# A gated cross-attention block on eight cores: padded first products, the second attention in the first one's order, one-hots in float32r, held loads and paired exponentials

## The chip, the cores and the metric

The kernel runs on the 8 cores of one Trainium2 chip, two dies of four cores each. Each core works on one of eight batch entries; no core waits for another. Every core has five engines with instruction streams of their own: PE (TensorE, matrix products into the eight banks of PSUM), DVE (VectorE), ACT (ScalarE), POOL (GpSimd) and SP (SyncE, which here only issues loads and stores). They meet through semaphores. The metric is the device time of the slowest core, in microseconds; lower is better.

## The reference

For each batch entry there are 256 tokens `x` of width 256 and 256 context rows. Four steps follow each other, all in float32, each on the layer norm of what stands so far:

```python
x = x + tanh(g_xattn[0]) * L0_xattn(layernorm(x), ctx, ctx, mask, Wq, bq, Wk, bk, Wv, bv)
x = x + tanh(g_ffn[0])   * L0_ffn(layernorm(x), gate_w, w_gate, w_up, w_down)
x = x + tanh(g_xattn[1]) * L1_xattn(layernorm(x), ctx, ctx)
x = x + tanh(g_ffn[1])   * L1_ffn(layernorm(x), w_shared_in, w_shared_out, w1_shared, w2, w_gate, gate_bias)
```

- `L0_xattn`: queries, keys and values by projections with biases, 16 heads of width 16, scores / 4, keys with mask 0 lowered by 10000, softmax, values.
- `L0_ffn`: softmax over 8 experts, and each expert takes the 64 tokens that want it most (`top_k` over the tokens), computes `silu(x w_gate) * (x w_up)` with 1024 hidden columns, then `w_down`, times the gate value, and adds the rows back at their tokens.
- `L1_xattn`: no projections, 16 heads, causal.
- `L1_ffn`: a shared SwiGLU, and a dense mixture of 8 experts of which the two best count for a token.

## The kernel before, in words

The program is written by hand, engine by engine: each engine has a function (`@block.tensor` and so on) that issues its instructions in the order of the source, and each instruction stands behind the waits written ahead of it. No scheduler moves anything. What an engine waits for holds up everything behind it on that engine. Tokens lie in two tiles of 128 rows (`t`), features in two parts of 128 (`d`).

**The front.** SP issues the loads of x, wk, ctxT, wq, wv, ctx, the gate weights and then the ring of expert weights (`gu_s`, four slots of 2 MB; `wd_s`, five slots of 1 MB) one after the other. ACT issues three small loads (mask, biases, `vectors`). PE begins with 7 products of zeros (`keep_warm`, line 716: 128x512 in bfloat16, results unused), which the program also puts into stretches where PE would stand idle. Then come L885 (a row of ones times the row `vectors`, so that all partitions get its numbers) and L888 (the key mask spread by a row); both use one row of PE's 128. Then come the projections of keys (L857) and queries (L868), the turned tokens (L723), and the first scores (L730).

**An attention** (`scores`, `turn_maxima`, `values`, `turn_output`; `layer` is 0 or 1). For each pair `p` of heads PE computes scores with queries as rows (L730); DVE takes the negative row maxima (`maxima`; L495 in the first, L498 and L499 in the second attention); when four heads have theirs, PE turns them (L804) and DVE adds them to the turned queries (`subtract_maxima`, L505). Only then does PE compute the scores with keys as rows (L737), from which ACT takes the exponentials (L379). Then PE multiplies by the values (L825), ACT or DVE copies the result (`o_t`, L387 or L510), PE turns it (L837), and DVE divides and adds (`add_output`). `B_HEADS` says in which order heads get their key-rowed scores, `B_BANKS` in which PSUM bank, `OUT` where the turned output lies and `OUT_FREE` after how many exponentials. In the second attention the causal mask is laid into the bank by products with -1e30 ahead of the scores (`hide_later_keys` L741, `hide_earlier_queries` L745).

**The expert feed-forward.** DVE picks 64 tokens per expert by eight rounds of top-8 on the turned gate values, counts their places and makes the one-hots `onehot` (token by expert and place). PE gathers the tokens by a product of `xn2` with the one-hots (`gather`, L972), for the first two experts, and after the first gate and up products for the other six. POOL multiplies the one-hots by the gate values (`gated`, L343), PE turns these (`turn_gates`, L980), ACT copies them (`gated_t`). Then, for 8 chunks `j` (four pairs of experts, two halves of the hidden width): `gate_or_up` (L995), ACT's silu (L429), DVE's product (L633), `turn_hidden` (L1006), `go_down` (L1019), and per pair `scatter` (L1026), which multiplies `gated_t` by the pair's result and adds up in one bank. SP reloads a slot of the ring when `up_ps` or `down_ps` says that it was used; w2 and the weights of the last step go into used slots (L267, L270).

**After it**, ACT splits the last step's weights into a high part in float32r and POOL makes the low part (L450, L349; 14 pieces), so that a float32 product becomes three float32r products (`hidden` L1120, `product` L1099). On ACT the 14 pieces stand ahead of `take_q(1, g)` (L366), which hands the second attention its turned queries (L1066).

## Time and profile before

| | us |
|---|---|
| median of 3 runs | 190.84 |
| the three runs | 191.6, 190.84, 175.24 |
| the profiled execution | 175.25 |
| its span, slowest core (core 0) | 173.5 |
| PE busy | 156.4 (90%) |
| DVE busy | 73.2 (42%) |
| ACT busy | 52.2 (30%) |
| POOL busy | 29.3 (17%) |
| loads | 30.88 MB, mean 178 GB/s |

A busy PE is occupied, not at its peak. Starts are counted from the span's first instruction. A float32 product shows as two PE instructions, a float32r or bfloat16 product and a float32 transpose as one.
### The profile page before, as it was taken

The page shows a single profiled execution, that of the slowest core. Times are in us where ns is not written, and L with a number is a line of the kernel's source. Part 1 is how long each engine was busy: PE and PEld are TensorE (multiplying, and loading weights), DVE is VectorE, ACT ScalarE, POOL GpSimd, SP SyncE. Part 2 cuts the span into 40 slices and gives each one's busy share as a digit, 9 for nine tenths or more (in the row PEclk, how much of TensorE's full clock was granted, in tenths as well). Part 3 has the DMA queues.
Part 4 walks back from the last instruction along what each step waited for, and adds up shares of the span by engine and source line. Part 5 has one row for each costly group of instructions (what it writes and reads, how often), then busy time and mean ns, then how long its engine had stood idle before and what let it go on. Part 6 is the DMA issues. An engine that isn't in the chain of part 4 may idle for free.

```text
span 173.5 us, 2772 instructions; the slowest of 8 cores (171.5 to 173.5 us)
## 1 busy us (share of the span) xinstructions
PE 156.4 (90%) x1094; PEld 88.8 (51%) x1094; DVE 73.2 (42%) x187; ACT 52.2 (30%) x105; POOL 29.3 (17%) x50
## 2 busy tenths in 40 slices
PE   7999989886769899999999999987999986999992
PEld 2386746452323435434444444552666663498882
DVE  6434646625469801302102102105474435426884
ACT  2301163543030004220220220399213556236000
POOL 4670000000200040000000000002999700200000
PEclk9999999999987999999999999999999999999999
DMA  6899999999910005999899999860000000000000
GB/s 130 282 285 315 236 387 361 298 329 327 321 68 0 4 0 208 291 327 317 317 336 304 342 346 357 317 234 0 2 4 0 4 0 4 0 0 2 4 30 30
DMA packets 4337, 30.88 MB, mean 178 GB/s; under 512 B 666, under 2 KB 932, under 8 KB 2148
## 3 DMA queue, kind: packets, MB, share of 16 engines
q1 hardware_dynamic: 4304, 30.69, 54.7%
q8 instruction: 9, 0.15, 0.4%
q14 instruction: 4, 0.03, 0.1%
q10 hardware_dynamic: 20, 0.01, 0.0%
HBM read 30.43 MB, written 0.26 MB: 177 GB/s over the span
## 4 chain that ended last, share of the span: by engine, by line
PE 75%; DVE 13%; ACT 4%; issue 3%; DMA 2%; POOL 1%; ACTq 1%; POOLq 0%; DVEq 0%
PE ps L995 16%; PE ps L1019 8%; PE ps L730 7%; PE ps L1099 7%; PE ps L1120 4%; PE ps L716 3%; PE ps L857 3%; PE ps L737 3%; PE ps L1006 3%; PE ps L825 3%; PE ps L1026 2%; PE ps L868 2%; ACT probs L379 2%; PE ps L972 2%; DVE top L609 2%
## 5 line engine op out<-in xcount | busy, mean ns | idle before, releaser
L716 PE MATMUL ps<-zerosb 128*128 128x512 bf16 x89 | 27.4, 429 | 4.1 <-DVE zerosb L533 1.0
L995 PE MATMUL ps<-gu_s,qk 128*64 128x512 f32 x128 | 30.5, 600 | 0.0
L379 ACT ACTIVATE probs<-ps 128x512 f32<-128x512 f32 (+1 forms) x32 | 15.2, 547 | 20.4 <-PE ps L737 20.4
L633 DVE TENSOR_TENSOR probs<-probs,ps 128x512 f32<-128x512 f32 x8 | 5.5, 688 | 34.2 <-PE ps L995 32.7
L294 POOL TENSOR_SCALAR rs<-mv 128x2 f32<-128x2 f32 x4 | 0.8, 192 | 101.4 <-DVE mv L480 101.4
L716 PEld LDWEIGHTS ps<-zerosb 128*128 128x128 bf16 x89 | 8.1, 105 | 18.0 <-issue 4.3
L1019 PE MATMUL ps<-wd_s,probs 128*64 128x256 f32 x128 | 15.2, 382 | 0.0
L995 PEld LDWEIGHTS ps<-gu_s,qk 128*64 128x64 f32 x128 | 8.3, 136 | 12.4 <-issue 11.7
L429 ACT ACTIVATE probs<-ps 128x512 f32<-128x512 f32 x8 | 4.8, 598 | 32.0 <-PE ps L995 32.0
L349 POOL TENSOR_TENSOR w_lo<-w_s,w_hi 128x512 fp32r<-128x512 f32 x10 | 12.3, 1265 | 0.9 <-DVE q_nat L485 0.9
L1019 PEld LDWEIGHTS ps<-wd_s,probs 128*64 128x64 f32 x128 | 8.9, 137 | 6.7 <-issue 3.1
L495 DVE TENSOR_REDUCE minus_max<-ps 128x4 f32<-128x1024 f32 x8 | 9.7, 1223 | 4.6 <-PE ps L730 4.6
L730 PE MATMUL ps<-qk 32*128 32x256 f32 x64 | 7.9, 399 | 1.4 <-ACT qk L363 0.6
L737 PE MATMUL ps<-qk 32*128 32x256 f32 x64 | 7.7, 397 | 0.7 <-DVE qk L505 0.7
L825 PE MATMUL ps<-probs,v_aug 128*32 128x256 f32 (+1 forms) x128 | 7.7, 358 | 0.4 <-DVE qk L505 0.4
L702 DVE SCALAR_TENSOR_TENSOR xn<-ps,wd,xn 128x256 f32<-128x256 f32 x14 | 6.8, 484 | 1.1 <-PE ps L1099 0.3
L730 PEld LDWEIGHTS ps<-qk 32*128 32x128 f32 x64 | 5.0, 184 | 4.0 <-ACT qk L363 1.6
L730 PE MATMUL ps<-k_t,qk 32*128 32x128 f32 (+1 forms) x64 | 6.5, 348 | 0.0
L505 DVE TENSOR_TENSOR qk<-qk,ps 128x256 f32<-128x256 f32 x8 | 3.4, 419 | 7.4 <-PE ps L804 7.4
L1006 PEld LDWEIGHTS ps<-ident,probs 128*128 128x128 f32 x32 | 3.4, 141 | 6.0 <-issue 4.9
L1099 PE MATMUL ps<-w_hi,hid_hi 128*128 128x512 f32 x16 | 6.3, 391 | 0.0
L1099 PE MATMUL ps<-w_lo,hid_hi 128*128 128x512 f32 x16 | 6.3, 391 | 0.0
(196 smaller groups left out, 241.2 us busy)
## 6 DMA issues: line engine op xcount, KB each, us to landing
gu_s<-in_gate_up SPq DMA_DIRECT2D x8, 2048.0 KB, 16.6
wd_s<-in_down SPq DMA_DIRECT2D x8, 1024.0 KB, 18.4
w_s<-in_w SPq DMA_DIRECT2D x1, 2048.0 KB, 12.7
wsi_s<-in_ws_in SPq DMA_DIRECT2D x1, 512.0 KB, 9.4
w_s<-in_w1s SPq DMA_DIRECT2D x1, 512.0 KB, 9.8
xs<-in_x SPq DMA_DIRECT2D x1, 256.0 KB, 3.0
wk_s<-in_wk SPq DMA_DIRECT2D x1, 256.0 KB, 3.2
ctxT_s<-in_ctxT SPq DMA_DIRECT2D x1, 256.0 KB, 5.5
```

Source lines behind the costliest of these rows:

```text
L349: pool.tensor_tensor(part_of[LO], raw, part_of[HI], ALU.subtract).then_inc(w_lo, 1)
L379: act.activation(probs[g % 2][:, h, 0:width], bank(B_BANKS[layer][m])[:, 0:width], ACT.Exp).then_inc(a["p_ok"], 1)
L495: dve.tensor_reduce(m[:, :, h:h + 2, MAX_ROW], ps[:, b:b + 2, :].rearrange("p b (t k) -> p t b k", t=TT), AX, ALU.max, negate=True).then_i ...
L716: pe.matmul(bank(b).rearrange("p (a b) -> p a b", a=4), zerosb[:], bcast(zerosb[:], 1, 4), start=True, stop=True, skip_group_check=True)
L730: return pe.matmul(bank(n % GH)[:, k0:k1], q_t[j:j + HW, g, t * P:(t + 1) * P], k_t[layer][j:j + HW, g, 0:k1 - k0], start=(layer == 0), st ...
L737: return pe.matmul(bank(B_BANKS[layer][m])[:, t * S:t * S + S - lo], k_t[layer][j:j + HW, g, t * P:(t + 1) * P], q_t[j:j + HW, g, lo:S], s ...
L825: last = pe.matmul(bank(VM)[32 * hh:32 * hh + 32, lo:S], v_aug[layer][:, t, GH * g + hh, :], probs[g % 2][:, hh, t * S:t * S + S - lo], st ...
L995: last = pe.matmul(bank(banks[j % 2])[64 * e:64 * e + 64, :], xin[:, d, 2 * pair + e, :], gu_s[j % GU_SLOTS][:, w, e, d, :], start=(d == 0 ...
L1006: last = pe.transpose(bank(HT[j % 2])[:, i * P:(i + 1) * P], h_s[:, j % 2, i * P:(i + 1) * P], ident[:])
L1019: last = pe.matmul(bank(DOWN)[64 * e:64 * e + 64, 0:D], hT_s[:, j % 2, i, 64 * e:64 * e + 64], wd_s[j % WD_SLOTS][:, e, i, :], start=(c == ...
L1099: last = pe.matmul(dst, stationary(a, k), moving(b, k), start=(k == 0 and i == 0), stop=(k == inner - 1 and i == len(PART_PRODUCTS) - 1))
L1120: last = pe.matmul(bank(HIDDEN_BANKS[i][k])[:, c * S:(c + 1) * S], w[a][:, d, lo:lo + P], xn3_p[b][:, d, :], start=(n == 0 and d == 0), st ...
```

## The change

Six edits, by place:

- **Held loads.** SP waits until wq is there before it issues wv and all that follows.
- **Padded first products.** `ones_row`, `vectors`, `mask_row` and `maskf` are set to zero on all 128 partitions by DVE, and L885 and L888 (L926 and L929 now) multiply all 128 rows. ACT's load of `vectors` waits for that memset.
- **One-hots in float32r.** The one-hots are written as float32r and no longer multiplied by the gate values. `xn2` is split into a high and a low float32r part (ACT and POOL), and a gather is two products. The one-hots themselves are turned, by products with a float32r identity (`turn_hots`). New products (`find_gates`) find the gate value of each gathered row, DVE brings it into a column (`gate_of`), and `take_pair` multiplies a pair's result by it and splits it into two float32r parts; a scatter is four float32r products.
- **Second attention's order.** It takes the heads in natural order in the banks of the first attention; the calls of `scores` and their neighbours are in another order, DVE subtracts the maxima sooner, and the masks are laid before the wait for the subtracted queries.
- **Paired exponentials.** From the eleventh head on (`PAIRED`), in both attentions, one instruction takes two heads that lie in neighbouring banks.
- **Memory.** The new tiles lie where tiles of finished stages were.

```diff
-B_HEADS = (tuple(range(NH)), (2, 3, 0, 1, 6, 7, 4, 5, 8, 9, 10, 11, 12, 13, 14, 15))
-B_BANKS = ((4, 5, 6, 4, 5, 6, 4, 5, 6, 4, 5, 0, 1, 2, 6, 3), (4, 5, 6, 4, 5, 6, 4, 5, 6, 0, 1, 5, 2, 3, 6, 0))
+B_HEADS = (tuple(range(NH)), tuple(range(NH)))
+B_BANKS = ((4, 5, 6, 4, 5, 6, 4, 5, 6, 4, 0, 1, 5, 6, 2, 3),) * 2
+PAIRED = 10
...
             sp.dma_start(wq_s[:], wq).then_inc(loaded["wq"], 16)
+            sp.wait_ge(loaded["wq"], 16)
             sp.dma_start(wv_s[:], wv).then_inc(loaded["wv"], 16)
...
-                    act.activation(probs[g % 2][:, h, 0:width], bank(B_BANKS[layer][m])[:, 0:width], ACT.Exp).then_inc(a["p_ok"], 1)
+                    b, n = B_BANKS[layer][m], 1 + (m >= PAIRED)
+                    act.activation(probs[g % 2][:, h:h + n, 0:width], ps[:, b:b + n, 0:width], ACT.Exp).then_inc(a["p_ok"], n)
...
+            act.wait_ge(vectors_zero, 1)
             act.dma_start(vectors[0:1, :], vector).then_inc(loaded["vectors"], 16)
...
+            act.activation(xn2_p[HI][:], xn2[:], ACT.Copy).then_inc(xn2_hi_ok, 1)
+            act.activation(ident_r[:], ident[:], ACT.Copy).then_inc(ident_r_ok, 1)
...
-                pool.tensor_tensor(gated[:, t, :, :], onehot[:, t, :, :], bcast(lg[:, t, :], 2, CAP), ALU.mult).then_inc(gated_ok, 1)
+            pool.tensor_tensor(xn2_p[LO][:], xn2[:], xn2_p[HI][:], ALU.subtract).then_inc(xn2_lo_ok, 1)
...
+            def take_pair(pair):
+
+                dve.tensor_scalar(y_p[HI][:, pair % 2, :], bank(DOWN)[:, 0:D], gate_of[:, pair:pair + 1], None, ALU.mult).then_inc(y_ok, 1)
+                dve.wait_ge(y_ok, 2 * pair + 1)
+                dve.scalar_tensor_tensor(out=y_p[LO][:, pair % 2, :], in0=bank(DOWN)[:, 0:D], scalar=gate_of[:, pair:pair + 1],
+                                         in1=y_p[HI][:, pair % 2, :], op0=ALU.mult, op1=ALU.subtract).then_inc(y_ok, 1)
...
+                for n in heads * layer:
+                    for t in range(TT):
+                        hide_later_keys(n, t)
+                for m in keyed:
+                    bank_is_free(layer, m)
+                    for t in range(TT * layer):
+                        hide_earlier_queries(m, t)
                 for m in keyed:
                     pe.wait_ge(a["qm_ok"], B_HEADS[layer][m] // GH + 1)
-                    bank_is_free(layer, m)
...
-            pe.matmul(bank(3)[:, 0:4 + NE1 + D], ones_row[0:1, :], vectors[0:1, :], start=True, stop=True).then_inc(vectors_ps, 1)
+            pe.matmul(bank(3)[:, 0:4 + NE1 + D], ones_row[:], vectors[:], start=True, stop=True).then_inc(vectors_ps, 1)
...
+                        for part in (HI, LO):
+                            last = pe.matmul(bank(GATHER[d])[:, e0 * CAP:e1_ * CAP], xn2_p[part][:, t, d * P:(d + 1) * P],
+                                             onehot[:, t, e0:e1_, :].rearrange("p e s -> p (e s)"), start=(t == 0 and part == HI),
+                                             stop=(t == TT - 1 and part == LO))
...
+                        last = pe.matmul(bank(GATES[t])[:, q * P:(q + 1) * P], pair_of(t, q), ident_r[:], start=True, stop=True)
...
+            def find_gates():
+
+                pe.wait_ge(lg_p_ok, 1)
+                for q in range(NPAIR):
+                    for t in range(TT):
+                        last = pe.matmul(bank(4)[:, 2 * NE * q:2 * NE * (q + 1)], pair_of(t, q), lg_p[:, t, :, :].rearrange("p h e -> p (h e)"),
+                                         start=(t == 0), stop=(t == TT - 1))
...
+                for part in (HI, LO):
+                    pe.wait_ge(y_ok, 2 * pair + part + 1)
+                    for t in range(TT):
+                        last = pe.matmul(bank(SCATTER)[:, t * D:(t + 1) * D], hot_t[:, t, pair, :], y_p[part][:, pair % 2, :],
+                                         start=False, stop=(pair == NPAIR - 1 and part == LO), skip_group_check=True)
...
-            scores(1, (3,), ())
-            scores(1, (4,), (0, 1), 1)
-            scores(1, (5,), (2, 3), 2)
+            keep_warm(2, 6)
+            scores(1, (3,), (0, 1))
+            scores(1, (4,), (2, 3), 1)
             turn_maxima(1, 1)
...
-            scores(1, (), (8, 9, 10, 11))
             turn_maxima(1, 3)
+            scores(1, (), (10, 11, 12, 13))
             turn_output(1, 1)
-            scores(1, (), (12, 13, 14, 15))
+            scores(1, (), (14, 15))
```

How this moves instructions, at three places. **DVE in the second attention**, from the first maxima on (`minus_max` the negative maxima of a pair of heads, `qk` the turned queries). Before:

```order
L498 TENSOR_REDUCE minus_max<-ps 128x2 [waits a_ps_1]
L499 TENSOR_REDUCE minus_max<-ps 128x2
L498 TENSOR_REDUCE minus_max<-ps 128x2 [waits a_ps_1]
L499 TENSOR_REDUCE minus_max<-ps 128x2
L498 TENSOR_REDUCE minus_max<-ps 128x2 [waits a_ps_1]
L499 TENSOR_REDUCE minus_max<-ps 128x2
L505 TENSOR_TENSOR qk<-qk,ps 128x256 [waits mm_ps_1]
```

With the change:

```order
L511 TENSOR_REDUCE minus_max<-ps 128x2 [waits a_ps_1]
L512 TENSOR_REDUCE minus_max<-ps 128x2
L511 TENSOR_REDUCE minus_max<-ps 128x2 [waits a_ps_1]
L512 TENSOR_REDUCE minus_max<-ps 128x2
L518 TENSOR_TENSOR qk<-qk,ps 128x256 [waits mm_ps_1]
L511 TENSOR_REDUCE minus_max<-ps 128x2 [waits a_ps_1]
L512 TENSOR_REDUCE minus_max<-ps 128x2
```

The first subtraction now stands ahead of the third pair's maxima.

**PE in the second attention**, the call with the first key-rowed scores (`causal_q`, `causal_k` the masks). Before:

```order
L716 MATMUL ps<-zerosb 128x512 [waits mx_ok_1,q_ok_1]
L741 MATMUL ps<-causal_q,identb 128x128 [waits qm_ok_1]
L741 MATMUL ps<-causal_q,identb 128x128
L745 MATMUL ps<-causal_k,identb 128x128 x2
L741 MATMUL ps<-causal_q,identb 128x128 x2
L745 MATMUL ps<-causal_k,identb 128x128 x2
L730 MATMUL ps<-k_t,qk 128x128 x2
L737 MATMUL ps<-qk,k_t 128x256 x2
```

With the change:

```order
L756 MATMUL ps<-zerosb 128x512 x2
L781 MATMUL ps<-causal_q,identb 128x128 [waits mx_ok_1,q_ok_1]
L781 MATMUL ps<-causal_q,identb 128x128 x3
L785 MATMUL ps<-causal_k,identb 128x128 x4
L770 MATMUL ps<-k_t,qk 128x128 [waits qm_ok_1]
L770 MATMUL ps<-k_t,qk 128x128
L777 MATMUL ps<-qk,k_t 128x256 x2
```

All eight mask products now run before the wait for the subtracted queries (`qm_ok_1`).

**PE in the feed-forward**, from the first gate products to the second chunk (`probs` held the one-hots). Before:

```order
L995 MATMUL ps<-gu_s,qk 64x512 x8
L972 MATMUL ps<-probs,xn 128x384 x4
L980 MATMUL ps<-ident,probs 128x128 x8
L995 MATMUL ps<-gu_s,qk 64x512 x4
L1006 MATMUL ps<-ident,probs 128x128 x4
```

With the change:

```order
L1049 MATMUL ps<-gu_s,qk 64x512 x8
L1014 MATMUL ps<-onehot,xn_hi 128x384
L1014 MATMUL ps<-onehot,xn_lo 128x384
...
L1034 MATMUL ps<-lg_p,onehot 128x16 x8
L1026 MATMUL ps<-ident_r,onehot 128x128 x8
L1049 MATMUL ps<-gu_s,qk 64x512 x4
L1062 MATMUL ps<-ident,probs 128x128 x4
```

Four float32 products became eight in float32r (the dots stand for three more such pairs), and eight products of 16 columns came in between.

## Rows read from the trace of the kernel before

**Rows 1.** Spans and mean granted clock of the cores.
```profile
core 0: 173.5 us, clock 0.990
core 7: 171.5 us, clock 0.979
```
**Rows 2.** Timeline of PE, core 0: start, length, line, tiles, rows*columns, count.
```profile
4.72 1.26 PE L885 MATMUL ps<-vectors,ones_row 1*128 1x268 f32 x2 [0.30 <-DMA vectors<-in_vector]
...
8.02 2.08 PE L857 MATMUL ps<-ctxT_s,wk_w 128*128 128x256 f32 x4
...
13.80 1.03 PE L857 MATMUL ps<-ctxT_s,wk_w 128*128 128x256 f32 x4
14.79 1.15 PE L730 MATMUL ps<-qk 32*128 32x256 f32 x16
```
**Rows 3.** Timeline of PE, core 7.
```profile
5.15 0.71 PE L885 MATMUL ps<-vectors,ones_row 1*128 1x268 f32 x2
...
12.76 1.15 PE L730 MATMUL ps<-qk 32*128 32x256 f32 x16
```
**Rows 4.** Windows of PE, core 7: stretch, length, busy (instructions), clock, DMA share, GB/s.
```profile
8.00:9.00 1.00, 1.00 (x5) 0.50 1.00 319
```
**Rows 5.** Timeline of PE, core 3, with the idle time and its releaser.
```profile
7.44 2.08 PE L857 MATMUL ps<-ctxT_s,wk_w 128*128 128x256 f32 x4 [1.32 <-DMA ctxT_s<-in_ctxT]
```
**Rows 6.** Load issues: destination, queue, count, KB each, us to landing.
```profile
w_s<-in_w SPq DMA_DIRECT2D x1, 2048.0 KB, 12.7
...
ctxT_s<-in_ctxT SPq DMA_DIRECT2D x1, 256.0 KB, 5.5
```
**Rows 7.** Timeline of DVE, core 0: the first normalization.
```profile
5.92 0.73 DVE L485 TENSOR_SCALAR xn<-xs,mv,rs 128x256 f32<-128x256 f32 x2 [0.69 <-POOL rs L295]
```
**Rows 8.** Chain of waits, core 0: start, length, line, instructions.
```profile
64.62 2.78 PE ps L972 x8
...
85.01 1.06 PE ps L1026 x4
...
154.37 0.79 PE ps L1108 x8
155.16 2.96 PE ps L1120 x24
```
**Rows 9.** The page: DMA busy share in tenths, 40 slices of 4.34 us.
```profile
DMA  6899999999910005999899999860000000000000
```
**Rows 10.** Timeline of SP's queue, core 0.
```profile
64.66 0.33 SPq L262 DMA_DIRECT2D gu_s<-in_gate_up  x1
...
101.00 0.33 SPq L267 DMA_DIRECT2D w_s<-in_w  x1
```
**Rows 11.** Timeline of ACT, core 0: the split and the queries.
```profile
114.60 4.25 ACT L450 ACTIVATE w_hi<-w_s 128x512 fp32r<-128x512 f32 x8
...
121.89 1.21 ACT L366 ACTIVATE qk<-ps 128x256 f32<-128x256 f32 x4 [0.35 <-PE ps L1066]
```
**Rows 12.** Chain of waits, core 0, second attention.
```profile
126.37 0.37 PE ps L804 x2
...
134.21 0.79 PE ps L825 x16
...
138.91 0.91 PE ps L737 x16
...
145.26 0.39 ACT o_t L387
```
**Rows 13.** Timeline of all engines, core 0, second attention.
```profile
127.36 0.41 DVE L505 TENSOR_TENSOR qk<-qk,ps 128x256 f32<-128x256 f32 x1
...
129.54 0.87 ACT L379 ACTIVATE probs<-ps 128x384 f32<-128x384 f32 x2 [6.44 <-PE ps L737]
```
**Rows 14.** Windows, core 0: length, busy of PE, PEld, DVE, ACT, POOL, clock, DMA.
```profile
48.00:52.00 4.00, 2.28 (x10) 0.84 (x10) 2.80 (x12) 1.70 (x3) 0.00 (x0) 0.87 0.14 59
116.00:120.00 4.00, 2.51 (x11) 1.10 (x10) 2.08 (x6) 4.00 (x9) 0.30 (x2) 1.00 0.03 12
```

More of the change, by code:

```diff
@@ L140, in build_program @@
         minus_max = [sb(f"minus_max{i}", [P, TT, GH, HW]) for i in range(2)]
-        probs = [sb(f"probs{i}", [P, GH, TT * S]) for i in range(2)]
+        with ExitStack() as probs_0:
+            probs0 = sb("probs0", [P, GH, TT * S], F32, probs_0)
+        onehot, hot_t = sb("onehot", [P, TT, NE, CAP], F32R), sb("hot_t", [P, TT, NPAIR, P], F32R)
+        probs = [probs0, sb("probs1", [P, GH, TT * S])]
         o_t = sb("o_t", [P, NG, S])
@@ L372, in exponentials @@
                     g, h = divmod(n, GH)
+                    if m >= PAIRED and m % 2 == 1:
+                        continue
                     act.wait_ge(a["b_ps"], m + 1)
@@ L622, in _ @@
                                       ALU.is_equal).then_inc(hot_ok, 1)
-            dve.tensor_scalar(lg[:], lg[:], tg[:, 2:3], None, ALU.mult).then_inc(scale_ok, 1)
+            chain.then(dve.tensor_scalar(lg_p[:, :, HI, :], lg[:], tg[:, 2:3], None, ALU.mult))
+            dve.scalar_tensor_tensor(out=lg_p[:, :, LO, :], in0=lg[:], scalar=tg[:, 2:3], in1=lg_p[:, :, HI, :],
+                                     op0=ALU.mult, op1=ALU.subtract).then_inc(lg_p_ok, 1)
             for k, (e0, e1_) in enumerate(((0, 2), (2, NE))):
@@ L627, in _ @@
                    .then_inc(xin_ok1, 1)
+            dve.wait_ge(gates_ps, 1)
+            for h in range(2):
+                found = bank(4)[64 * h:64 * h + 64, 0:NPAIR * (2 * NE + 2)].rearrange("p (q r) -> p r q", q=NPAIR)
+                chain.then(dve.tensor_copy(gate_of[64 * h:64 * h + 64, :], found[:, h, :]))
+                dve.tensor_tensor(gate_of[64 * h:64 * h + 64, :], gate_of[64 * h:64 * h + 64, :], found[:, NE + h, :], ALU.add)\
+                   .then_inc(gates_ok, 1)
+            def take_pair(pair):
[3 more added lines that the diff above has]
+                                         in1=y_p[HI][:, pair % 2, :], op0=ALU.mult, op1=ALU.subtract).then_inc(y_ok, 1)
             for j in range(CHUNKS):
@@ L649, in _ @@
             norm(2, lambda t: q_nat[:, t, :, 0:W])
-            for p in range(PAIRS):
+            maxima(1, 0)
+            maxima(1, 1)
+            subtract_maxima(1, 0)
+            maxima(1, 2)
+            maxima(1, 3)
+            subtract_maxima(1, 1)
+            for p in (4, 5):
                 maxima(1, p)
-                if p % 2 == 0 and p > 0:
-                    subtract_maxima(1, p // 2 - 1)
-            subtract_maxima(1, NG - 1)
+            subtract_maxima(1, 2)
+            for p in (6, 7):
+                maxima(1, p)
+            subtract_maxima(1, 3)
             attention_output(1)
@@ L765, in scores @@
                         pe.wait_ge(a["mx_ok"], p - 1)
+                heads = [2 * p + i for p in pairs for i in range(2)]
                 if keyed:
@@ L1004, in turn_hidden @@
                     pe.wait_ge(xin_ok0, 2)
+                else:
+                    pe.wait_ge(gates_ok, 2)
                 for i in range(IT):
@@ L1023, in scatter @@
             def scatter(pair):
-                pe.wait_ge(y_ok, pair + 1)
-                for t in range(TT):
-                    last = pe.matmul(bank(SCATTER)[:, t * D:(t + 1) * D], gated_t[:, t, pair, :], y_s[:, pair % 2, :],
-                                     start=False, stop=(pair == NPAIR - 1), skip_group_check=True)
+                for part in (HI, LO):
[3 more added lines that the diff above has]
+                                         start=False, stop=(pair == NPAIR - 1 and part == LO), skip_group_check=True)
                 last.then_inc(scat_ps, 1)
             keep_warm(WARM, GATE[0])
+            pe.wait_ge(xn2_hi_ok, 1)
+            pe.wait_ge(xn2_lo_ok, 1)
             gather(0, 2, 0)
```

99 lines of the change are left out of this document (51 added, 48 removed).

## The prediction

> **What bounds the kernel now.** I read the spans of the cores first: the time is that of the slowest, core 0 with 173.5 us, while core 7 needs 171.5 [rows 1]. The chain of waits puts 75% of the span on PE, so I look for what makes PE late and for what PE waits on. The PE timeline of the first 16 us says where the cores part: the first score products (line 730) start at 14.79 us on core 0 [rows 2] and at 12.76 on core 7 [rows 3]. 173.5 - 14.79 is 158.7, and 171.5 - 12.76 is 158.7 too. So what core 0 loses ahead of its first scores goes straight into the time, and a gain there does as well.
>
> On core 0 four instructions of 256 columns take 2.08 us at 8.02 and 1.03 at 13.80 [rows 2]: PE ran at the lower level, 1.2 GHz, until some 13 us. Core 7 had been at the higher level early, since its product L885 takes 0.71 [rows 3] against 1.26 [rows 2]; then it fell, and stands at 0.50 in 8 to 9 us with PE busy throughout [rows 4]. What lay between were the products of one row (L885, L888) and a wait. I read this as: products that use 1 of 128 rows don't hold the clock up.
>
> In the expert feed-forward PE has no gap: its chain rows follow each other, and the loads run at a full DMA share from slice 15 to slice 26, counted from 0 [rows 9]. Line 262's load of a freed slot at 64.66 opens that stream, and w2 is issued at 101.00 [rows 10] and lands 12.7 us later [rows 6], at 113.7. ACT then begins to split the weights at 114.60 and comes to the queries of the second attention at 121.89, having idled 0.35 [rows 11]. In the second attention no engine is full: score calls, exponentials and maxima wait for each other.
>
> **The change part by part.** The sum is made against the profiled execution, 175.25 us with a span of 173.5. The median of the three runs shown, 190.84, lies 15.6 above it; the lowest of them is 175.24.
>
> *Front: padded products, held loads.* L885 and L888 now use 128 rows; their columns, and so their price at one clock, stay. If the clock is up by 8.0, the five groups from 8.02 to 14.79 (6.77 us) take 0.99 each (13.80 to 14.79) for the four of 256 columns and about 0.43 for the four transposes, an estimate of half of what is left of 6.77: 4.4, so 2.4 saved. Bounds: nothing, if the clock rises where it did; with the clock up at 4.7, half of 4.72 to 8.02 more, 1.6, so 4.0. The slowest of eight cores counts, so I take 2.4, not the upper end. A core that is fast early waits for ctxT, as core 3 did at 7.44 [rows 5]: ctxT needs 5.5 us [rows 6] beside the loads queued behind it. Those loads (wv and all after) now wait for wq, SP's queue stands still until then, and ctxT and wq share the engines with nothing else. What is late next: the whole prefetch of weights, by some 3 us; it ends in slice 11 (48 us, [rows 9]) and its last slots are wanted after 64.66, so this costs nothing. ACT's load of the vectors waits for one small memset on DVE, which ends before ACT comes to it. DVE's four new memsets push the first normalization, 5.92 to 6.65 [rows 7], by less than 1 us; its reader stands behind L857, after 9.8 on core 0 and about 8.2 with the clock up. Nothing.
>
> *One-hots in float32r.* One float32 product is two instructions; a float32r product is one, and 24 of 256 columns take 2.96, 0.123 each [rows 8]. First gather: 8 instructions as before, nothing. Second gather: 2.78 [rows 8] becomes 8 x 0.123 x 384/256 = 1.48, so -1.3. New gate products, 8 of 16 columns: bounds 0.099 (L1108, 0.79/8, 8 columns) and 0.123 [rows 8]; I take 0.1, the nearer in columns: +0.8. The 8 turned one-hots cost about what the transposes did, as both hang on their weight loads. The scatter: 1.06 [rows 8] becomes 4 x 0.123 = 0.49, so -0.57, three times in the stream: -1.7. After the last down product DVE makes y in two instructions of about 0.42 (a 128x256 tile, [rows 13]), the second beside the first half of the scatter: -0.57 + 0.42, -0.1. POOL's and ACT's new splits of xn2 lie beside the top-k rounds. Together -2.3, of which 2.2 lies ahead of ACT's split. No row has float32r under 256 columns: bounds are the 0.123 above and four passes, an estimate of 0.123 x 2 for 128 columns; the latter adds 1.0 in the first gather and 1.0 in the turned one-hots. I take the first, from the only float32r rows.
>
> *What the loads give back.* The stream runs at full share, so it lands no sooner after 64.66 than now: w2 at 113.7. ACT would start its split at 114.60 - 2.2 = 112.4 and waits 1.3; less the idle 0.35, the queries come about 1.0 late. Bounds: 0 (w2 lands sooner because it is asked for sooner) and 2.0 (the stream takes 1 us more when all cores ask at once). Feed-forward net: -2.3 + 1.0 = -1.3.
>
> *Second attention's order.* The first subtraction stood behind the third pair's maxima: its turned maxima were there at 126.74 [rows 12], it ran at 127.36 [rows 13]. It now comes first (-0.6), and eight mask products run before the wait for it (-0.2): the first exponentials move from 129.54 [rows 13] to 128.7. Then new waits: the third turning of maxima uses the bank of the first values and stands behind exponentials 6 and 7 (0.87, [rows 13]) and the copy (0.39, [rows 12]) with only 0.79 of values [rows 12] as cover: +0.46. The first turned output waits for exponentials 8 and 9: +0.3. The last score call holds two heads instead of four, half of 0.91 [rows 12] less before the values: -0.45. Sum: -0.5. Bounds -1.2 (no new wait) and +0.6 (the -0.45 and the -0.6 gone).
>
> *Paired exponentials.* Two of 384 columns take 0.87 [rows 13]; one of 768 saves at most one start and its readers need both heads anyway. Nothing, in either attention.
>
> Sum: -2.4 - 1.3 - 0.5 = -4.2, so 175.25 - 4.2 = **171.0 us**.
>
> **Rivals.** *The clock does not rise earlier* (0.15): 175.25 - 1.3 - 0.5 = 173.5. For it: rows of zeros may not count, and PE was occupied from 4.72 on without a long gap [rows 2] and yet slow. Against it: the warm-up products are zeros too, and they raised core 7. The Trainium skill, "TensorE: Matmul & The Clock Gate", Part 1, says that the gate follows how busy the array has lately been; by that rule, taken as time occupied, padding would change nothing and 173.5 would be the time. The trace does not agree with it in this form: occupied stretches of one-row products neither raised the clock [rows 2] nor held it [rows 4].
>
> *The loads give nothing back* (0.20): 170.0. For it: w2 would be asked for 2 us sooner. Against it: the DMA share is full [rows 9].
>
> *The second attention gains nothing or loses* (0.15): 171.6 to 172.1, by the bound above. For it: two new waits of PE behind ACT.
>
> *float32r under 256 columns takes four passes* (0.06): +2.0, of which the turned one-hots' part hides behind the late loads: 172.1.
>
> *The clock falls in the second attention* (0.04), the other side: fewer warm products and a 1 us wait for the queries. This attention spans about 26 us (121 to 147); at half clock its products take twice as long, an estimate of +10 or more: 181. It decides from 8.4 us at the lower level on, where the 4.2 gained are lost. Against it: the clock fell where PE was busy 2.28 of 4 us, not at 2.51 of 4 [rows 14], and the stretch in question stays above.
>
> **The numbers.** The forecast has 0.40. The range leaves out the 181 and the far ends: low 168.5 (front 4.0, feed-forward 2.0 with 0.3 given back, second attention 0.75), high 173.8 (no earlier clock, feed-forward 1.3, second attention 0.15). 2% of 175.25 is 3.5, about what a measurement of this kernel can tell from no change: faster means under 171.75. The forecast mostly and the rival without late loads lie below, the others above or astride: faster 0.62, same 0.33, slower 0.05.
>
> **What would show it.** Front: L885's successors at 1.0 instead of 2.1 on every core, first scores near 12.4 on the slowest, no core at 0.50 between 8 and 11. One-hots: second gather near 1.5, scatters near 0.5, one instruction a product. Loads: ACT's split starting behind a DMA and the queries behind ACT. Second attention: first exponential 0.8 sooner after the query transposes, last values 0.5 sooner. It is wrong if first scores still start after 14, if the split waits for nothing, or if a stretch of 0.50 stands in the second attention.

## The result, and the profile after

The changed kernel took 172.78 and 172.87 us, the kernel before on the same chip 175.24 and 175.45: a ratio of 0.986 [0.981, 0.990], 1.4% less, where 2.4% were forecast. Two more executions of each ran with the clock lowered on one die (186 and 191 us) and are left out, with which the medians would be 179.41 and 183.14, and the kernels `again`, `thin`, `nohold` and `fill` below ran on a chip whose granted clock stood at 0.81 for stretches of the feed-forward, so that their times are not used. On two other chips the change gave 172.08 against 175.4 (0.981 [0.979, 0.983]) and 172.52 against 175.47 (0.984 [0.980, 0.987]): 2.5 to 3.3 us in all, of the 4.2 forecast.

The spans of the changed kernel, core by core:

```profile
core 0: 169.1 us, clock 0.987
core 1: 171.0 us, clock 0.978
core 5: 169.0 us, clock 0.978
core 7: 170.9 us, clock 0.978
```

Six of the eight cores stand between 169.0 and 169.4, 3.5 to 3.9 below the typical core of before (its median is 172.9), and cores 1 and 7 set the time. What makes them late is seen at two places. The first is the front. PE on core 0 (start, length, line, tiles, rows*columns, count, and in brackets the idle time before it and what ended it), to be held against [rows 2]:

```profile
6.96 1.13 PE L898 MATMUL ps<-ctxT_s,wk_w 128*128 128x256 f32 x4 [0.92 <-DMA ctxT_s<-in_ctxT]
...
11.61 1.15 PE L770 MATMUL ps<-qk 32*128 32x256 f32 x16
```

and on core 1:

```profile
4.79 1.26 PE L926 MATMUL ps<-vectors,ones_row 128*128 128x268 f32 x2 [0.37 <-DMA vectors<-in_vector]
...
7.55 1.91 PE L898 MATMUL ps<-ctxT_s,wk_w 128*128 128x256 f32 x4
...
12.78 1.15 PE L770 MATMUL ps<-qk 32*128 32x256 f32 x16
```

Four instructions of 256 columns take 1.13 on core 0, so its clock was up when they began, and 1.91 on core 1. First scores start at 10.78 to 11.89 on six cores and at 12.78 and 12.67 on cores 1 and 7; before, they started at 12.76 to 14.79.

The second place is ahead of the second attention. Windows of 3 and 4 us (length, busy time of PE, PEld, DVE, ACT and POOL, granted clock, DMA share, GB/s), first core 0, then core 1:

```profile
112.00:116.00 4.00, 2.59 (x10) 1.02 (x10) 2.52 (x7) 4.00 (x8) 0.65 (x2) 1.00 0.00 0
```

```profile
112.00:116.00 4.00, 2.61 (x15) 1.09 (x11) 2.44 (x6) 4.00 (x9) 0.00 (x0) 0.98 0.29 115
116.00:119.00 3.00, 2.93 (x9) 1.12 (x9) 0.93 (x4) 2.63 (x6) 1.72 (x3) 0.50 0.00 0
```

Core 1 goes to the lower level, 1.2 GHz, for 3.4 us; cores 5 and 7 do the same, and core 0, about as busy before it, does not. In the one profile of the kernel before, none of the eight cores fell there. In this stretch PE has little but warm-up products (L756) while DVE normalizes, and then turns the queries (L1126). Core 1, PE, and under it ACT taking the queries:

```profile
115.24 3.74 PE L756 MATMUL ps<-zerosb 128*128 128x512 bf16 x9 [0.78 <-DVE xs L677]
118.78 1.26 PE L1126 MATMUL ps<-ident,q_nat 128*128 128x128 f32 x8
...
119.43 1.21 ACT L373 ACTIVATE qk<-ps 128x256 f32<-128x256 f32 x4 [0.80 <-PE ps L1126]
```

The nine warm-up products, three of them queued for each of three waits, run at half speed and have not ended when the normalized queries are there (DVE's L498 ends at 118.01). They hold the turns up: from the feed-forward's last sum to the turns it is 4.28 us on core 1 and 3.58 on core 0, so a fall costs 0.70. On core 0 ACT shows what [rows 11] and [rows 13] showed before:

```profile
110.29 4.25 ACT L463 ACTIVATE w_hi<-w_s 128x512 fp32r<-128x512 f32 x8
...
117.54 1.21 ACT L373 ACTIVATE qk<-ps 128x256 f32<-128x256 f32 x4 [0.30 <-PE ps L1126]
124.22 0.87 ACT L389 ACTIVATE probs<-ps 128x384 f32<-128x384 f32 x2 [5.47 <-PE ps L777]
```

In the feed-forward, the chain of waits on core 0 (start, length, line, instructions), against [rows 8]:

```profile
61.41 1.61 PE ps L1014 x8
63.02 0.79 PE ps L1034 x8
...
81.48 0.67 PE ps L1083 x4
...
104.85 1.89 PE ps L1049 x8
...
106.83 0.70 DVE probs L664
...
107.58 0.66 PE ps L1062 x4
108.24 3.63 PE ps L1075 x32
```

The second gather, 2.78, is now 1.61; the new products that find the gate values (L1034) cost 0.79; a scatter within the stream, 1.06, is now 0.67. The third scatter has vanished from the chain: it begins at about 106.7, and PE then waits for DVE. The same place in the chain of the kernel before:

```profile
111.03 1.06 PE ps L1026 x4
112.09 0.45 PE ps L1006 x4
112.54 3.63 PE ps L1019 x32
```

From the end of the chunk's last gate-or-up products (L995, now L1049) to the start of the down products (L1019, now L1075) it was 1.51 (111.03 to 112.54) and is 1.50 (106.74 to 108.24). The slower scatter had been covering a wait for ACT's silu and DVE's product.

Every stage, then, in us:

| stage | forecast | core 0 to core 0 | slowest to slowest (0 to 1) |
|---|---|---|---|
| span's start to the first scores | -2.4 | -3.18 | -2.01 |
| to the queries (107.10 before) | -1.3 | -1.17 | -0.45 |
| queries to the first exponential (7.65 before) | -0.8 | -0.97 | -0.97 |
| from there to the last sum of the attention (17.49 before) | +0.3 | +0.46 | +0.46 |
| from there to the end of the span | 0 | +0.47 | +0.48 |
| sum | -4.2 | -4.4 | -2.5 |

### The profile page after: what moved, and what is told of

Read it like the earlier page. It is cut to its first block, busy times and chain, and to the rows that moved or that the text cites. A ratio compares the mean times of both kernels' runs of the same rounds, so it can differ in the third digit from the quotient of the medians.

```text
span 171.0 us, 2785 instructions; the slowest of 8 cores (169.0 to 171.0 us)
## 1 busy us (share of the span) xinstructions
PE 153.8 (90%) x1101; PEld 89.4 (52%) x1101; DVE 76.8 (45%) x199; ACT 52.7 (31%) x101; POOL 28.5 (17%) x49
## 4 chain that ended last, share of the span: by engine, by line
PE 68%; DVE 20%; issue 3%; ACT 3%; DMA 2%; POOL 1%; ACTq 0%; POOLq 0%; DVEq 0%
PE ps L1049 16%; PE ps L1075 8%; PE ps L770 7%; PE ps L756 5%; DVE xn L742 5%; PE ps L1181 4%; PE ps L777 3%; PE ps L1062 3%; PE ps L898 3%; PE ps L866 2%; PE ps L909 2%; DVE top L626 2%; DMA vectors<-in_vector 2%; PE ps L878 2%; PE ps L845 2%
## 5 line engine op out<-in xcount | busy, mean ns | idle before, releaser
L756 PE MATMUL ps<-zerosb 128*128 128x512 bf16 x88 | 28.7, 448 | 3.6 <-DVE zerosb L546 1.0
L1049 PE MATMUL ps<-gu_s,qk 128*64 128x512 f32 x128 | 30.5, 600 | 0.0
L389 ACT ACTIVATE probs<-ps 128x512 f32<-128x512 f32 (+3 forms) x26 | 14.9, 628 | 20.3 <-PE ps L777 20.3
L756 PEld LDWEIGHTS ps<-zerosb 128*128 128x128 bf16 x88 | 8.2, 108 | 17.7 <-issue 4.0
L1075 PE MATMUL ps<-wd_s,probs 128*64 128x256 f32 x128 | 15.2, 381 | 0.0
L1049 PEld LDWEIGHTS ps<-gu_s,qk 128*64 128x64 f32 x128 | 8.5, 136 | 12.2 <-issue 11.4
L1075 PEld LDWEIGHTS ps<-wd_s,probs 128*64 128x64 f32 x128 | 8.9, 137 | 6.3 <-issue 2.5
L777 PE MATMUL ps<-qk,k_t 32*128 32x256 f32 (+1 forms) x64 | 6.5, 347 | 0.3 <-DVE qk L518 0.3
```

Of the source, the lines that this page charges most:

```text
L389: act.activation(probs[g % 2][:, h:h + n, 0:width], ps[:, b:b + n, 0:width], ACT.Exp).then_inc(a["p_ok"], n)
L756: pe.matmul(bank(b).rearrange("p (a b) -> p a b", a=4), zerosb[:], bcast(zerosb[:], 1, 4), start=True, stop=True, skip_group_check=True)
L777: return pe.matmul(bank(B_BANKS[layer][m])[:, t * S:t * S + S - lo], k_t[layer][j:j + HW, g, t * P:(t + 1) * P], q_t[j:j + HW, g, lo:S], s ...
L1049: last = pe.matmul(bank(banks[j % 2])[64 * e:64 * e + 64, :], xin[:, d, 2 * pair + e, :], gu_s[j % GU_SLOTS][:, w, e, d, :], start=(d == 0 ...
L1075: last = pe.matmul(bank(DOWN)[64 * e:64 * e + 64, 0:D], hT_s[:, j % 2, i, 64 * e:64 * e + 64], wd_s[j % WD_SLOTS][:, e, i, :], start=(c == ...
```

## The experiments

The theory after this reading: the parts that PE runs were about as forecast, except the scatters; the rest of the missing 1.7 us are cores whose clock rises late in the front (about 1 us each), the fall ahead of the second attention (0.7), and something at the very end (0.47). The rivals: that cores 1 and 7 are late for a reason of their own; that the padding is not what raised the clock; that the second attention or the loads gave nothing or took something.

**The changed kernel again, three times** (`again`, `again_b`, `again_c`), nothing edited.

> The changed kernel once more, to see how its eight cores spread. In its first profile five cores took 169.0 to 169.4 us and cores 1 and 7 took 171.0, since there TensorE's clock rose only at about 10 us (first scores at 12.7 instead of 10.8 to 11.9) and fell again for 3.4 us ahead of the second attention. Theory A: which core is late is chance, from execution to execution; then other cores are late here, the slowest is again at about 171 and the time at 172.8. Theory B: cores 1 and 7 are late for a reason of their own (their place on the chip); then the same two are late here.

> The changed kernel once more, beside the others of this call, since the chip of the last call had TensorE's clock down for long stretches of the feed-forward (78 to 93 and 106 to 121 us), whatever the kernel. What is read: the first scores of each core (10.8 to 12.3 there, 10.8 to 12.8 in the first profile), the fall ahead of the second attention (3 of 4 cores there that were not already down, 3 of 8 in the first profile), the time from the queries to the last sum (24.6 us in every core so far; 25.1 before the change).

> The changed kernel, as the base of this call: 172.1 (172.8 in its first profile), one or two cores whose clock rises past 8.4 us, one or more that fall ahead of the second attention.

In the first of these no core's clock rose past 7.1 us (first scores 10.8 to 12.3). In the second cores 0 and 7 were the late ones (9.5 and 8.5), and core 4 fell; in the third no core was late and cores 0, 1, 2 and 6 fell. So which core is late is chance, as theory A had it. From the queries to the last sum it was 24.6 us on every core, but for one that fell late (core 1 of `again_c`, 24.9).

**Unpadded products** (`thin`, `thin_b`):

```diff
-pe.matmul(bank(3)[:, 0:4 + NE1 + D], ones_row[:], vectors[:], ...)
+pe.matmul(bank(3)[:, 0:4 + NE1 + D], ones_row[0:1, :], vectors[0:1, :], ...)
-pe.matmul(place_of(VM), mask_row[:], maskf[:], ...)
+pe.matmul(place_of(VM), mask_row[0:1, :], maskf[0:1, :], ...)
```

> The changed kernel with the two first products back to one row of 128 (L926, L929), all else as changed, the held loads too. Theory A (the padding raises the clock): the four key products at 7 us take 2.0 instead of 1.1 on most cores, first scores start at 13 to 14.8, and the slowest core loses about 2 us: 174.8. Theory B (the held loads did it, by an earlier ctxT and so no gap in PE): first scores at 10.8 to 12.8 as with the padding, time within 0.3 of the changed kernel.

> The changed kernel with the two first products back to one row, once more: the chip of the first time had its clock down in the feed-forward, so only the front could be read there (six of eight cores rose past 11.8 us, first scores up to 14.6). Theory A (the padding is worth the front's 2 us): first scores of the slowest core at 14 to 14.8, time 174.2, 2.0 above the changed kernel. Theory B (what the front gains is lost behind it, on the cores that wait for loads): 172.5 to 173.

PE of `thin_b`, core 0:

```profile
4.62 1.25 PE L926 MATMUL ps<-vectors,ones_row 1*128 1x268 f32 x2 [0.21 <-DMA vectors<-in_vector]
...
7.91 2.08 PE L898 MATMUL ps<-ctxT_s,wk_w 128*128 128x256 f32 x4
...
14.80 0.93 PE L770 MATMUL ps<-qk 32*128 32x256 f32 x12
```

That is [rows 2] again, in a kernel that has all the rest of the change. In the two runs 12 of 16 cores rose only past 11.8 us, two were up early and fell again at 7.3 and 7.8, two stayed up; first scores came at 13.8 us in the mean, 14.80 on the slowest. With the padding the mean is 11.3 to 11.8. The time was 174.2 against 172.5 for the changed kernel beside it on the same chip: 1.7 us, theory A. L926 takes 1.25 us at the lower level with one row and 1.26 with 128 (core 1 of the changed kernel, above), so PE is occupied equally; what differs is the rows. The Trainium skill, "TensorE: Matmul & The Clock Gate", Part 1, has the gate follow how busy PE has recently been. Read as time occupied, `thin_b` speaks against it; read as the part of the array that is fed, zeros included, it agrees.

**No held loads** (`nohold`):

```diff
-            sp.wait_ge(loaded["wq"], 16)
```

> The changed kernel without SP's wait for wq: wv, ctx, the gate weights and the expert weights are issued behind wq at once, as before the change. Theory A (the padding does all of the front): first scores within 0.3 of the changed kernel's 10.8 to 12.8, time 172.8. Theory B (ctxT beside the other loads is late): L898's first products wait for ctxT up to 8.5 or so, first scores 1 us later on the fast cores (12 to 13.8), time up to 1 us longer, and the DMA stream of the expert weights starts 3.4 us sooner, which helps nothing.

Core 0, with the longest wait of this run:

```profile
7.57 1.13 PE L897 MATMUL ps<-ctxT_s,wk_w 128*128 128x256 f32 x4 [1.39 <-DMA ctxT_s<-in_ctxT]
```

First scores at 11.1 to 12.6, 11.9 in the mean, against 11.5 in the changed kernel beside it (`again`). The difference, 0.3 us, is within what the mean differs from one execution of the changed kernel to the next (11.3 to 11.8), so a gain by holding the loads is not shown; the padding makes the front.

**More warm-up products** (`fill`, `fill8`, `fill8_b`): five around the last scatter, and in `fill8` and `fill8_b`, which are one kernel, an eighth at the start.

```diff
+            keep_warm(2, GATE[0])
             scatter(NPAIR - 1)
+            keep_warm(3, GATE[0])
...
-WARM_START, WARM, WARM_ROUND = 7, 3, 3
+WARM_START, WARM, WARM_ROUND = 8, 3, 3
```

> The changed kernel with 2 more warm-up products ahead of the last scatter and 3 behind it, in the 0.59 and 0.78 us in which PE waits for DVE. Theory A (the clock falls at 114 to 116 us on some cores because PE works too little there): no core shows a fall ahead of the second attention, ACT comes to the queries 7.25 us behind the start of its split on every core (7.8 to 8.1 where the clock fell), the slowest core gains 0.5: 172.3. Theory B (something else brings the clock down): cores still fall there. What it could cost: the 5 products take 0.22 each and end before PE's next work is ready, so nothing; at most 0.3.

> The changed kernel with 5 more warm-up products around the last scatter (2 ahead, 3 behind), and 8 instead of 7 of them at the start, which end at 4.64 instead of 4.21 and so close the 0.37 us in which PE waits for the biases ahead of L926. Theory A (the clock asks for unbroken work): no core's clock rises later than 7.1 us (with the gap, cores 1 and 7 of the first profile rose at 10.0 and 9.7), first scores of the slowest core at 12.3 or sooner instead of 12.8; and no core falls ahead of the second attention: ACT's split and the queries are 7.25 us apart on all cores instead of 8.0 on some. The slowest core gains 0.5 to 1.0: 172.0. Theory B (a late rise and a late fall are chance, whatever PE does there): some cores still rise past 9 or fall at 113 to 118, time as the changed kernel's.

> The kernel with the 6 further warm-up products once more, as the base of the next two. 171.3 last time, beside 172.1 for the changed kernel; all cores' first scores at 12.0 us or sooner, no fall ahead of the second attention.

The same stretch in `fill8`, core 1:

```profile
111.00:115.00 4.00, 3.64 (x17) 1.25 (x14) 2.63 (x7) 4.00 (x9) 0.15 (x1) 1.00 0.05 21
```

No core of `fill8`, `fill8_b`, `sooner`, `shift` or `best`, which all have these five products, fell there: 0 of 40, against 18 of 56 in the kernels without them on the same chips and the first. It is not the eighth product: none of the eight cores of `fill`, which lacks it, fell to the lower level there, and 11 of the 24 of `again`, `thin` and `nohold` beside it did. The filling costs nothing: the feed-forward's last sum stands 101.6 to 101.9 us behind the first scores with and without, but for one core of `again_b` (102.3) and one of `fill8_b` (102.6).

In the front, the clock rose past 8.4 us on 11 of 72 cores with 7 products at the start, and on 2 of 32 with 8. A late rise goes with a wait for a small load: 25 of these 104 cores waited 0.29 us or more ahead of L926, for the vectors (as core 1 above, whose 0.37 the expectation of `fill8` puts down to the biases) or for the biases (0.43 on core 7), and all 13 late ones are among them. The other 12 had the clock up by 5.9 us all the same, so the wait alone does not decide. The two late ones with 8 products (in `sooner`) waited 0.95 us for the vectors and 0.68 for the biases, so an eighth product narrows the chance and doesn't end it. `fill8` took 171.28 against 172.08 for the changed kernel on the same chip; the intervals touch (0.9776 [0.9752, 0.9800] and 0.9812 [0.9791, 0.9834]). On its second chip (`fill8_b`) the same kernel took 171.46, 0.977 of the kernel before.

**The second attention as before the change** (`oldorder`): the tables `B_HEADS`, `B_BANKS`, `OUT`, `OUT_FREE` and `VALUES_COPIED` of layer 1, its calls, DVE's order and `scores` taken back, and

```diff
-PAIRED = 10
+PAIRED = (10, NH)
```

> The changed kernel with the second attention as before the change: the order of heads and calls, the banks, the masks behind the wait, the subtractions behind the next pair's maxima, one exponential per head; the first attention and all else stay changed. The prediction priced this part at -0.5. Theory A (it is worth that): from the queries to the first exponential 7.65 instead of 6.68 us, from there to the last sum 17.49 instead of 17.95, together 0.5 longer on every core. Theory B (the 0.5 comes from something else, such as the paired exponentials or the earlier split): 24.6 us as in the changed kernel.

ACT of `oldorder`, core 2:

```profile
117.60 1.21 ACT L373 ACTIVATE qk<-ps 128x256 f32<-128x256 f32 x4 [0.30 <-PE ps L1118]
125.26 0.88 ACT L389 ACTIVATE probs<-ps 128x384 f32<-128x384 f32 x2 [6.44 <-PE ps L770]
```

7.6 to 7.7 to the first exponential and 17.5 from there to the last sum, on every core, as before the change: the part is worth 0.51 us, theory A. The time was 172.94, 0.86 above the changed kernel. Of the rest, a part has a cause that both the prediction and the reading above passed over: the two attentions share `scores`, so taking it back reached the first one too. Its last sum comes 28.24 us behind the first scores before the change and in `oldorder` (28.4 on some cores), and 27.93 to 27.98 with the change. DVE's choice of the tokens follows, and of these 0.3 us the first expert products keep 0.03 on core 0 and 0.1 to 0.4 on the others. What is left was not taken apart; three cores of the profile fell.

**One head to an exponential** (`unpaired`):

```diff
-PAIRED = 10
+PAIRED = NH
```

> The changed kernel with one head to each exponential in both attentions (the order and the banks as changed). The prediction put the pairing at nothing. Theory A: from the queries to the last sum 24.6 us as with pairs, within 0.1, since the values wait for both heads of a pair anyway; time within 0.3 of the changed kernel's 172.1. Theory B (an instruction less on the path each time): 24.8 to 25.2.

24.63 us from the queries to the last sum, as with pairs: nothing. Nor is the first attention's gain of 0.3 the pairing's: it ends at 27.93 here too. The time, 172.80, was taken on a chip on which the changed kernel did not run, and three cores of the profile fell. The six exponentials take 2.41 instead of 2.25, and the copy behind them waits 0.11 less.

**Half a scatter** (`nolow`; the low parts of the experts' results are left out of the sum):

```diff
-                for part in (HI, LO):
+                for part in (HI,):
```

> The changed kernel whose scatter takes only the high part of a pair's result: two products instead of four (the low parts are left out of the sum). A scatter of four takes 0.67 us inside the stream. Theory A (the third scatter lies beside ACT's silu and DVE's product, for which PE waits there anyway, 1.51 us before the change and 1.50 with it): the first two scatters get 0.33 each, the third nothing, the last 0.5: PE comes to the last sum 1.2 us sooner behind the first scores; the split of w2 then starts behind its load on more cores, so the queries gain less than 1.2. Theory B (all scatters are on the path): 1.5 us sooner.

The last sum came 100.8 us behind the first scores instead of 101.85 in the mean (`again_b`, on the same chip): 1.1, nearer to theory A's 1.2 than to 1.5. So the third scatter's time is indeed free. The time was 171.71. The queries came only 0.65 sooner in the mean, since ACT's split now waits for w2 on most cores; core 4 gave most back:

```profile
111.22 4.27 ACT L463 ACTIVATE w_hi<-w_s 128x512 fp32r<-128x512 f32 x8 [0.99 <-DMA w_s<-in_w]
...
118.09 1.17 ACT L373 ACTIVATE qk<-ps 128x256 f32<-128x256 f32 x4
```

**The queries sooner** (`sooner`, upon `fill8`):

```diff
                 act.activation(part_of[HI], raw, ACT.Copy).then_inc(w_hi, 1)
-            for g in range(NG):
-                take_q(1, g)
+                if i == NE1 + 1:
+                    for g in range(NG):
+                        take_q(1, g)
```

> As fill8, and ACT takes the queries of the second attention after 10 of its 14 weight pieces instead of after all. Theory A (w2's load, by way of the split that stands ahead of the queries, gives back part of the feed-forward's gain): on the cores where the split starts late behind the load (2 and 4 in fill8: 98.84 and 99.61 us behind the first scores, 98.5 elsewhere) the queries come 0.1 to 0.8 sooner, now as PE's turns allow (105.7 behind the first scores on every core); the slowest core gains 0.2 to 0.4: 171.0. Theory B (PE's turns set the queries everywhere): nothing, 171.3. What it could cost: the last 4 pieces run behind the queries, in 5.5 us in which ACT is idle, and the low parts behind them on POOL end some 8 us ahead of their use: nothing.

ACT of `sooner`, core 7, where the split waits 0.54 us for w2, first, and of `fill8`, core 4, where it waits 1.03, second:

```profile
110.33 4.27 ACT L463 ACTIVATE w_hi<-w_s 128x512 fp32r<-128x512 f32 x8 [0.54 <-DMA w_s<-in_w]
...
116.93 1.21 ACT L373 ACTIVATE qk<-ps 128x256 f32<-128x256 f32 x4 [1.30 <-PE ps L1129]
```

```profile
110.85 4.27 ACT L463 ACTIVATE w_hi<-w_s 128x512 fp32r<-128x512 f32 x8 [1.03 <-DMA w_s<-in_w]
...
117.72 1.17 ACT L373 ACTIVATE qk<-ps 128x256 f32<-128x256 f32 x4
```

With `sooner` the queries come 105.7 to 105.9 us behind the first scores on all eight cores; in `fill8` 105.7 to 106.5. Theory A holds as a mechanism. The time, 172.02, gained nothing against 171.46 for `fill8_b` on the same chip; in the profiled execution, 172.02 too, the two cores that were late in the front set it.

**DVE's program shifted** (`shift`, upon `fill8`):

```diff
+                if j == 3:
+                    for i in range(20):
+                        dve.memset(spare[:, i:i + 1], 0.0)
```

> As fill8, and DVE runs 20 more memsets of one column in the feed-forward's fourth chunk, where it is idle for 3 us. In every kernel with the change the end takes 3.48 to 3.57 us from PE's last product to the end of the span (3.01 before the change), and DVE's product ahead of the second hidden half starts 0.48 us behind PE (0.11 before), at the time at which a block of instructions is fetched. Theory A (DVE's program has grown, and its fetches fall there): with 20 instructions more the fetches come at other places, the 0.36 goes away (1.14 instead of 1.50 idle ahead of that product) or stands elsewhere, and the end is 3.0 to 3.4. Theory B (something of the change itself, as where the tiles lie): 1.50 and 3.5 as before.

DVE's product ahead of the second hidden half, in the timeline of the changed kernel and in that of `shift`, both core 0:

```profile
153.75 0.69 DVE L705 TENSOR_TENSOR hid<-hid,ps 128x512 f32<-128x512 f32 x1 [1.50 <-PE ps L1181]
```

```profile
153.54 0.69 DVE L709 TENSOR_TENSOR hid<-hid,ps 128x512 f32<-128x512 f32 x1 [1.14 <-PE ps L1187]
```

The transfer of instructions by queue q14, by the DMA view of core 0 (queue, kind, packets, MB, share of the 16 engines), in the changed kernel between 154 and 155 us, when this product has already begun, and in `shift` between 127 and 128:

```profile
q14 instruction: 1, 0.01, 3.1%
```

```profile
q14 instruction: 1, 0.01, 3.1%
```

1.50 is 1.14 again, what the kernel before had, and DVE's last sum ends 0.92 behind PE instead of 1.05, on all eight cores. So 0.13 of the end's 0.47 hung on where DVE's instructions stand in its program: theory A, for that part. That the fetch of a block causes it is inferred: in every kernel with the 1.50, a transfer on q14 begins 0.6 to 1.0 us behind this product on all cores, and in `shift` and `best` it went away together with the wait; but it begins behind the product and not ahead of it.

The other 0.34, between DVE's last sum and the end of the span (2.13 before, 2.47 with the change on core 0), did not move. The traces show where it stands: the last store takes 1.7 us in both, and of the waits by which the engines end the program together, POOL's two last semaphore instructions start 0.08 us apart before and 0.41 with the change, in every kernel with it. By the view of that line, before and then with the change, core 0:

```profile
L97 POOLq EVENT_SEMAPHORE  x2: 17/17/17, 173.3 to 173.4; - x2
```

```profile
L98 POOLq EVENT_SEMAPHORE  x2: 17/17/17, 168.6 to 169.0; - x2
```

DVE's memsets could not reach that. Why POOL is late there was not tested, but the pattern is that of DVE's product: in all these kernels a transfer on q14 begins 0.7 to 1.0 us behind POOL's last instruction on every core, and in the kernel before none comes there. So a fetch of POOL's instructions is the first candidate.

**All that helped** (`best`): `sooner`, with

```diff
             pe.transpose(bank(2)[:, 0:2 * NG], bqk_s[0:2 * NG, :], ...).then_inc(bqk_ps, 1)
+            keep_warm(2, 6)
...
+                if j in (1, 3, 5):
+                    for i in range(27):
+                        dve.memset(spare[:, j // 2, i:i + 1], 0.0)
```

> All that helped, together: 8 warm-up products at the start, 2 more ahead of the wait for the vectors, 2 ahead of and 3 behind the last scatter, the queries after 10 of 14 weight pieces, and 81 small memsets on DVE in three idle stretches of the feed-forward. Theory A: no core rises past 7.1 us, first scores at 12.1 or sooner; no fall; queries 105.7 behind the first scores on all cores; DVE's product ahead of the second hidden half waits 1.14 as in shift; and if the 0.35 at the end come from a fetch of DVE's last instructions, the shift by 81 brings that fetch ahead of the end and 2.45 becomes 2.1. Time 170.6 to 170.9. Theory B: the end stays at 2.45 (then it is not DVE's program), and the late rises stay chance: 171.3.

PE of `best` on core 1, one of its two slowest, with 169.0 us:

```profile
4.77 1.03 PE L761 MATMUL ps<-zerosb 128*128 128x512 bf16 x2
5.60 1.04 PE L932 MATMUL ps<-vectors,ones_row 128*128 128x268 f32 x2
...
11.60 1.15 PE L775 MATMUL ps<-qk 32*128 32x256 f32 x16
```

Every core rose by 6.8 us, first scores at 11.3 to 11.6, no fall, queries 105.7 to 106.0 behind them, and the spans lie between 168.5 and 169.0. The time was 171.16 (0.978 [0.975, 0.980]) against 172.52 for the changed kernel on the same chip (0.984 [0.980, 0.987]) and 175.47 before: level with `fill8` and `shift` (0.978 and 0.977 of the kernel before on their chips), so what was added to `fill8` is not shown to shorten the time. The end stayed at 2.47 to 2.66, so the 0.34 are not a matter of DVE's program, and theory A falls there.

## Why the prediction was right and wrong

On the slowest core 1.7 of the 4.2 us are missing: 0.4 in the front, 0.7 by the fall of the clock, 0.1 in the rest up to the queries and 0.5 at the end.

*Front (-2.4; measured -2.0 between the slowest cores, -3.2 on core 0).* The reading of [rows 2 to 4] was right: products of one row left the clock down or let it fall on 14 of 16 cores, and padding them raised it, which `thin_b` shows at 1.7 us of the time. What failed is the step to the slowest core. I took the front of core 0 with the clock up by 8.0 and called it the slowest of eight; on cores 1 and 7 the clock rose at 10.0 and 9.7, and their front ends at 12.78 and 12.67. All such cores had waited 0.3 to 0.95 us for a small load ahead of L926.

*One-hots (-2.3; measured -1.2).* The second gather (-1.17 for -1.3) and the products that find the gates (+0.79 for +0.8) were right. The scatters, put at -1.7, gave -0.8. They were mis-sized: 0.17 a product (0.67 for four) where I took 0.123 from [rows 8], and the third one saved nothing, since it had been cover. I had read the first scatter's row and multiplied by three without reading what stood behind the third. The first gather, 8 instructions in 1.08 us as before, shows that float32r of 128 columns is not dearer than float32 was; that rival falls.

*Loads (+1.0; measured 0 to 0.3 here, up to 0.8 in later runs).* On core 2, the worst, the queries came 106.29 us behind the first scores where PE's turns allowed 105.97; on core 0 and core 1 nothing was given back. In `again_b` (core 2) and `fill8` (core 4), where the split waited 1.07 and 1.03 us for w2, it was 0.8 and 0.7. The mechanism is there, and `nolow` shows it at the gain that I had reckoned with: of 1.1 us more on PE, 0.4 were given back. With half the forecast gain on PE, less came of it. That the two misses, 1.1 short and 1.0 too much, leave core 0 at -1.17 where -1.3 was forecast is luck.

*Second attention (-0.5; measured -0.51, by its own undoing).* Its parts were 0.17 and 0.15 off, against each other, so the exact sum is partly luck. *First attention (0; measured -0.3 at its end).* No step spoke of it, and little of it reached the queries. *Paired exponentials (0; measured 0).*

*The fall of the clock (0.04, at 181).* It came, and not as priced. I had excluded it by a busy share, [rows 14]; but the clock fell on core 1 behind 2.61 us of 4 and stayed up on core 0 behind 2.59. And I had let it last through the attention, where it lasts 3.4 us and costs 0.70. That is a term of the sum on the cores that it hits, not another case. Why the clock falls there with the change on a third of the cores, and on none in the profile before, was not found; five warm-up products ended it.

*The end (0; measured +0.47).* No step spoke of it. 0.13 hang on the place of DVE's instructions, shown by `shift`; 0.34 stand between POOL's last two instructions, and their cause stays open.

The range, 168.5 to 173.8, holds the 172.8; the chances leaned the wrong way, 0.62 on faster by over 2% where it came out within 2%.

## What to carry to other kernels

Where the slowest of many cores counts, price a step by the core that it helps least: list the start of each stage on all cores first, and what differs among cores that do the same work. When an operation that recurs gets cheaper, read what stands behind each of its places, since at one of them it may be the cover of a wait. Warm-up products put into the waits around the last scatter cost nothing here and ended a fall of the clock; where the clock falls all the same, those queued ahead of critical work become the delay (0.70 us here).

## What the runs showed of the hardware

Zeros in 127 added rows bring the clock up: the same instructions, the same occupied time, 11.3 to 11.8 us instead of 13.7 to 13.8 to the first scores (means over the cores). With the same program the clock rises at 3.7 us on one core and at 10 on another, and another core is late in the next execution. The Trainium skill, "TensorE: Matmul & The Clock Gate", Part 1, says that the moment depends on where in the gate's own rhythm the work begins; the runs agree for the cores without a wait, which rise at 3.7 to 7.1 us, while a rise past 8.4 was seen only behind a wait of 0.29 us or more. In every kernel with the change but `shift` and `best`, one DVE instruction waits 0.36 us longer, and the queue q14 brings a block of instructions just behind it; 20 memsets of one column ahead of it moved both away. What holds POOL 0.34 us longer at the end of every kernel with the change was not found.
